# Attention blocks with an 8-bit softmax: the exponentials, their sums and the reciprocals in rings of four buffers in place of two

**Profiler page.** How to read it: one execution, slowest core, us unless ns; L and a number is a source line. 1 busy time by engine, 2 the same in 40 slices (tenths; PEclk the granted TensorE clock), 3 DMA queues, 4 the chain that set the end, 5 groups by cost and what they waited for, 6 DMA issues and landing times.

```text
span 3133.9 us, 65706 instructions
## 1 busy us (share of the span) xinstructions
PE 2698.6 (86%) x16476; PEld 1987.7 (63%) x16476; DVE 2177.1 (69%) x4384; ACT 2340.6 (75%) x7930; POOL 2246.2 (72%) x4582
## 2 busy tenths in 40 slices
PE   2568898988889998888899888989888899988887
PEld 2345666766666676666666666667666666766666
DVE  3477777777777777777777777777777777777752
ACT  0468777888777788877788877778887777888762
POOL 0478787777777777777777777877777777777751
PEclk9778999999999999999999999999999999999999
DMA  2233333333333332333333333333333333323311
GB/s 86 43 69 62 75 66 71 71 65 74 66 71 67 74 72 62 73 65 74 65 75 67 68 64 75 65 71 71 65 74 66 70 67 73 72 63 72 65 38 27
DMA packets 617875, 209.88 MB, mean 67 GB/s; under 512 B 548304, under 2 KB 617296, under 8 KB 617296
## 3 DMA queue, kind: packets, MB, share of 16 engines
q1 hardware_dynamic: 617552, 207.06, 31.1%
HBM read 55.99 MB, written 16.78 MB: 23 GB/s over the span
## 4 chain that ended last, share of the span: by engine, by line
PE 44%; ACT 21%; POOL 15%; issue 9%; DVE 4%; DMA 4%; SPq 2%; POOLq 0%; DVEq 0%; ACTq 0%
PE L L450 25%; ACT ex L595 12%; POOL pn L950 12%; PE L L471 11%; ACT L595 4%; DMA xin<-in_x 3%; PE S L531 3%; PE L L442 2%; PE O L547 2%; ACT gelu L623 1%; POOL rstd L964 1%; DVE bn L873 1%; ACT L623 1%; ACT hq_hi L610 1%; SPq L373 1%
## 5 line engine op out<-in xcount | busy, mean ns | idle before, releaser
L950 POOL TENSOR_SCALAR pn<-ex,inv_total,inv_delta 128x128 uint8<-128x128 f32 x4096 | 1855.7, 472 | 685.7 <-DVE inv_total L781 685.5
L595 ACT ACTIVATE ex<-S,shift 128x128 f32<-128x128 f32 x4096 | 1285.0, 395 | 392.2 <-POOL pn L950 381.6
L749 DVE TENSOR_REDUCE negmax<-S 128x8 f32<-128x1024 f32 x512 | 621.3, 1214 | 32.4 <-PE S L531 31.1
L595 ACT ACTIVATION_READ_ACCUMULATOR ex<-S,shift 128x1 f32 x2176 | 497.7, 229 | 0.0
L471 PE MATMUL L<-w,y 128*128 128x256 f32 x2048 | 463.6, 379 | 2.2 <-DVE xb L847 1.0
L450 PE MATMUL L<-hf_hi,w_hi 128*128 128x512 f32 x1024 | 436.8, 427 | 1.5 <-DVE hf_lo L806 1.5
L471 PE MATMUL L<-wo,o 128*128 128x256 f32 x1024 | 317.4, 437 | 120.9 <-ACT o L602 119.8
L471 PEld LDWEIGHTS L<-w,y 128*128 128x128 f32 x2048 | 381.6, 190 | 53.5 <-DVE xb L847 1.8
L450 PE MATMUL L<-hf_lo,w_hi 128*128 128x512 f32 x1024 | 405.2, 396 | 0.0
L450 PE MATMUL L<-hf_hi,w_lo 128*128 128x512 f32 x1024 | 404.5, 395 | 0.0
L547 PE MATMUL O<-pt,vp 128*32 128x128 f16 x4096 | 225.4, 234 | 139.5 <-DMA pt<-pn 139.3
(11 more groups left out here) (100 smaller groups left out, 4367.4 us busy)
## 6 DMA issues: line engine op xcount, KB each, us to landing
xin<-in_x SPq DMA_DIRECT2D x32, 512.0 KB, 3.9
xr<-in_x SPq DMA_DIRECT2D x32, 512.0 KB, 3.6
xin<-in_ctx SPq DMA_DIRECT2D x32, 512.0 KB, 3.7
out<-xb SPq DMA_DIRECT2D x64, 256.0 KB, 2.2
pt<-pn SPq DMA_TRANSPOSE x512, 3.1
ex<-in_ff_w SPq DMA_DIRECT2D x2, 1024.0 KB
w<-in_ff_w SPq DMA_DIRECT2D x1, 1024.0 KB, 7.6
ex<-in_a_wq SPq DMA_DIRECT2D x2, 256.0 KB
```

Of the source, the lines that this page charges most:

```text
L595: last = act.activation(ex[:, r, h * P:(h + 1) * P], S[:, 2 * r + q, (h % 4) * P:(h % 4 + 1) * P], ACT.Exp, bias=shift[:, r, h:h + 1], sca ...
L749: dve.tensor_reduce(negmax[:, r, :], heads(S[:, 2 * r:2 * r + 2, :].rearrange("p a n -> p (a n)")), AX.X, ALU.max, negate=True).then_inc(m ...
L950: last = pool.tensor_scalar(low[:, h, :, 0], ex[:, r, h * P:(h + 1) * P], inv_total[:, r, h:h + 1], inv_delta[:, 4 * att + 3:4 * att + 4], ...
```

**Starting point.**

| what | value |
|---|---|
| median of 3 runs | 3134.2 us (3133.53 to 3135.39) |
| the profiled execution, its own time | 3135.66 us |
| span of the profile | 3133.9 us |
| TensorE matmul busy | 2698.6 us, 86% |
| ScalarE busy | 2340.6 us, 75% |
| GpSimd busy | 2246.2 us, 72% |
| VectorE busy | 2177.1 us, 69% |

**Task.**

```python
def _attn(x, ctx, wq, wk, wv, wo, bo, dq, dk, dv, dw):
    ...
    sim = jnp.einsum('bhid,bhjd->bhij', _fq(q, dq, 128.0, 8), _fq(k, dk, 128.0, 8)) * SCALE
    attn = jax.nn.softmax(sim, axis=-1)
    out = jnp.einsum('bhij,bhjd->bhid', _fq(attn, dw, 0.0, 8), _fq(v, dv, 128.0, 8))
    ...
h1 = _ln(x, ln1_g, ln1_b)
x = _attn(h1, h1, ...) + x
h2 = _ln(x, ln2_g, ln2_b)
x = _attn(h2, context, ...) + x
h3 = _ln(x, ln3_g, ln3_b)
hg = h3 @ ff_w1 + ff_b1
a, g = jnp.split(hg, 2, axis=-1)
x = a * jax.nn.gelu(g, approximate=False) @ ff_w2 + ff_b2 + x
```

**Modification.** The buffers `ex`, `total` and `inv_total` go from two to four, each step t uses buffer t % 4 of them, and the two waits that guard them (ScalarE before it writes `ex`, VectorE before it writes `inv_total`) look four steps back in place of two. `pn`, `pt`, `S`, `negmax` and `shift` keep their two buffers. The order of the instructions on each engine is the same.

```diff
@@ -43,6 +43,7 @@
+EX = 4
@@ -209,11 +210,11 @@
-        ex = sb("ex", [P, 2, 1024], F32)
+        ex = sb("ex", [P, EX, 1024], F32)
...
-        total = sb("total", [P, 2, 8], F32)
-        inv_total = sb("inv_total", [P, 2, 8], F32)
+        total = sb("total", [P, EX, 8], F32)
+        inv_total = sb("inv_total", [P, EX, 8], F32)
@@ -322,7 +323,7 @@
-        stage = ex[:, :, :].rearrange("p r n -> p (r n)")
+        stage = ex[:, 0:2, :].rearrange("p r n -> p (r n)")
@@ -585,14 +586,14 @@ def exps(it, t, q):
-                n, r, att = it.duo(t), t % 2, t // 8
+                n, r, e, att = it.duo(t), t % 2, t % EX, t // 8
                 if q == 0:
                     act.wait_ge(shift_done, n + 1)
-                    wait(act, norm_done, n - 1)
+                    wait(act, norm_done, n - EX + 1)
                 for h in range(4 * q, 4 * q + 4):
-                    kw = {"accum_out": total[:, r, h:h + 1]} if q >= 2 - ACT_SUMS[t] else {}
-                    last = act.activation(ex[:, r, h * P:(h + 1) * P], S[:, 2 * r + q, (h % 4) * P:(h % 4 + 1) * P],
+                    kw = {"accum_out": total[:, e, h:h + 1]} if q >= 2 - ACT_SUMS[t] else {}
+                    last = act.activation(ex[:, e, h * P:(h + 1) * P], S[:, 2 * r + q, (h % 4) * P:(h % 4 + 1) * P],
@@ -766,19 +767,19 @@ def row_sum(it, t), def sum_inverse(it, t):
-                    dve.tensor_reduce(total[:, r, 0:m], heads(ex[:, r, 0:m * P]), AX.X, ALU.add).then_inc(total_done, 1)
+                    dve.tensor_reduce(total[:, e, 0:m], heads(ex[:, e, 0:m * P]), AX.X, ALU.add).then_inc(total_done, 1)
...
-                wait(dve, norm_done, n - 1)
-                dve.reciprocal(inv_total[:, r, :], total[:, r, :]).then_inc(inv_done, 1)
+                wait(dve, norm_done, n - EX + 1)
+                dve.reciprocal(inv_total[:, e, :], total[:, e, :]).then_inc(inv_done, 1)
@@ -940,15 +941,15 @@ def normalise(it, t):
-                    last = pool.tensor_scalar(low[:, h, :, 0], ex[:, r, h * P:(h + 1) * P],
-                                              inv_total[:, r, h:h + 1], inv_delta[:, 4 * att + 3:4 * att + 4],
+                    last = pool.tensor_scalar(low[:, h, :, 0], ex[:, e, h * P:(h + 1) * P],
+                                              inv_total[:, e, h:h + 1], inv_delta[:, 4 * att + 3:4 * att + 4],
```

More of the change, by code:

```diff
@@ L768, in row_sum @@
             def row_sum(it, t):
-                n, r = it.duo(t), t % 2
+                n, e = it.duo(t), t % EX
                 dve.wait_ge(exp_done, (n + 1) * 2)
```

**After the run.** The edit cost 1.3% of the run time.

The changed kernel takes 3176.87 us (median of 4 runs, 3174.89 to 3178.99) against 3134.19 us before; the ratio is 1.0133, 95% interval 1.0121 to 1.0145. The change makes the kernel 43 us slower.

A forecast was written before the change was run, and what follows sets the result against it. The prediction took GpSimd's order to set the pace in the layer norm stretch, with TensorE full or ScalarE busy in most of the round. A gain of 0.8 us times 31, about 25 us, gave 3108 us, range 3075 to 3131.

The forecast's parts named there:

- What the change lifts: ScalarE's 381.6 us wait for the normalisation, some 12 us in each of about 31 rounds, mostly absent or hiding slack elsewhere.
- The layer norm stretch: Where the clock falls to 0.67: GpSimd's additions still pace both norms, exponentials move up; 0.6 to 1.0 us a round.
- TensorE's 3.63 us gap: TensorE's idle time in the layer norm stretch, before the first output projection; claimed about 0.9 us shorter by an earlier O copy.
- the rest of the round passes as before: Outside the layer norms TensorE is full or ScalarE busy, so the lifted wait was taken not to matter; no size given.
- The sum: Gain in the layer norm stretch over all rounds: 0.8 us times 31, about 25 us.
- a shorter gap may bring the clock back sooner: In the layer norm stretch, full clock back earlier after TensorE's shorter gap; up to another microsecond a round.
- The other side as forecast: Exponentials, sums and maxima slow GpSimd's chain, three passes of 0.4 us a round; ends near 3147 us; slower 0.08.

**Why the prediction was wrong.**

The forecast was 3108 us (3075 to 3131); the kernel took 3176.87 us against 3134.19.

- **What the change lifts, right.** ScalarE's wait of 381.6 us for the normalisation is gone. The forecast had most of it hiding slack, and other waits of ScalarE (for TensorE, the shift and the bias additions) grew by 372 us.
- **The layer norm stretch, right.** The forecast had GpSimd's bias additions still pacing both layer norms, the exponential pass following the norm of xa, TensorE's 3.63 us gap shorter by 0.9 us and the transposes of x earlier by 0.6. Measured in one round: both norms still wait for the additions, the gap is 2.45 us (1.2 shorter), and the query projection behind the transposes begins 0.78 us earlier in the round.
- **That the rest of the round passes as before, wrong; this is the step that failed.** The sum, 0.8 us times 31 rounds, carried the gain straight to the round's end and let the clock only help. In place of that the granted clock fell to 0.50 (1.2 GHz) a second time in 17 of 24 rounds, for 3.4 us, as TensorE's unchanged wait of 1.50 us for the first layer norm's output ended or up to 1.4 us later; its matmuls then started 0.43 us apart in place of 0.23. Rounds with this fall took 93.9 us, rounds without it 91.9, before 92.17. This is the main cause of the loss. It is shown by filling that one wait with six matmuls whose result is thrown away: the changed kernel went from 3176.87 to 3140.69 us and had no second fall, while the same six in the kernel before changed nothing (3136.32 us against 3136.84 in the same runs). The larger buffers alone, with the old waits, took 3135.47 us, and relaxing ScalarE's wait only in the four steps of the layer norm stretch (VectorE's in all) gave the full loss, 3177.7 us.
- **That a shorter gap may bring the clock back sooner, wrong.** The half-clock stretch of the layer norms stayed 13.7 us long. With the second fall filled away, TensorE reached the query projection 1.1 us earlier, but ran six of its matmuls wholly or partly at half clock where it had run two, and 0.38 us of the lead was left; the mean round was 92.17 us, as before. With fills in all four long waits, which kept the clock at 1.00 in the whole round, the ring of four took 3080.46 us and the ring of two 3120.03. So the lifted wait is worth 39.6 us (1.27 us a round) at full clock, more than the 25 us of the sum, and without the added matmuls the half-clock stretches took all of that and 43 us more.
- **The other side as forecast, wrong mechanism.** It was GpSimd slowed by work beside it. One normalisation instruction took 469 ns after and 472 ns before, and GpSimd was busy 2237.7 us against 2246.2.

Why the same wait is followed by a fall in one kernel and not in the other can be read from the traces: it is where the wait lies after the clock's return, the end of the round's first half-clock stretch. In the round shown of the kernel before, the clock returns at 1565.03 and the wait ends 14.1 us later; in that of the changed kernel it returns at 1580.04 and the wait ends 13.6 us later. The Trainium skill, page "TensorE: Matmul & The Clock Gate", Part 1: The HAM clock gate, says that the window by which the gate judges is free-running and is not reset when a kernel starts, so that the point of its change depends on where the first matmul lands in it. The traces agree that the place against the clock's changes decides. Over 27 rounds each of the kernel before, the changed kernel, the one with larger buffers and the old waits, and the one with ScalarE's wait relaxed in four steps, the 47 waits that were followed by the fall ended 12.2 to 13.70 us after the return, and the 61 that were not ended 13.73 to 14.7 us after it; the fall, where it came, began 13.65 us after the return. Two rounds of the changed kernel lie on either side of that edge. In this one the clock returned at 2703.03 and fell again:

```profile
2716.73 0.77 PE L451 MATMUL L<-hq_hi,q_hi 128*128 128x512 f32 x1 [1.51 <-DVE hq_lo L807]
```

In this one it returned at 1300.15 and stayed full:

```profile
1313.89 0.47 PE L451 MATMUL L<-hq_hi,q_hi 128*128 128x512 f32 x1 [1.50 <-DVE hq_lo L807]
```

In the kernel before no wait ended sooner than 13.92 us after the return, so 0.2 us sooner would have brought it to that edge. This is a reading of four traces; no run moved the wait by itself.

**What to carry to other kernels.**

On a kernel where TensorE is busy nine tenths of the time, read the granted clock of each stretch before you sum up waits, and how near each wait of TensorE lies to a fall: here half a microsecond's shift of TensorE's work against the clock brought a second fall elsewhere in the round, and a change that is worth 39.6 us with the clock full made the kernel 43 us slower. Where a change comes out slower with the same instructions and shorter waits, look for new half-clock stretches and test them by filling the wait just before them with matmuls that are thrown away. Then judge the change with the clock held full in both kernels: here that turned a loss of 1.3% into a gain of 1.3%.

**What the hardware showed that was not expected.**

- A wait of 1.5 us, with TensorE busy before and after it, can be followed by a fall to 1.2 GHz of 3.4 us; a round with it took 93.52 us, one without it 91.90. Whether it came went by 0.03 us in the place of the wait: falls followed waits that ended up to 13.70 us after the clock's return, none followed those that ended from 13.73 us on.
- In the kernel before, the half-clock stretches of neighbouring rounds begin 92.16 us apart in the clock records, 29 of them in a row, and nearly all are 13.7 us long; the rounds take 92.17 us. With one wait filled the changed kernel had the same 92.17 us a round, though with the clock full throughout its round takes 90.42. It may be that the rounds fall into step with the clock's changes; no run tested it.
- 38 more matmuls a round in TensorE's waits made the changed kernel 96 us faster (3080.46 against 3176.87 us), and 43 a round made the kernel before 17 us faster (3120.03 against 3136.87).
